# Bias rows fetched for each slot tile, and one product for router and shared up

## The chip, the cores and the metric

One core of one Trainium2 chip. TensorE (PE), VectorE (DVE), ScalarE (ACT), GpSimd (POOL) and SyncE (SP) each run their own instruction stream and meet at semaphores. The metric is the device time of the whole kernel in microseconds: before the change 2327.15 us, the median of three runs (2325.67 to 2327.96).

## The reference

```
xn = layernorm(x)                                  # x: 6250 x 512
x  = x + gnn(xn) + mix(xn)
   gnn: h = xn + segment_sum(xn[src], dst)         # 100000 edges
        relu(relu(h @ W1 + b1) @ W2 + b2)
   mix: q, k, v = xn @ w_qkv;  linear attention of 8 heads;  @ w_proj + b_proj
x2 = layernorm(x)
y  = gelu(x2 @ Ws1 + bs1) @ Ws2 + bs2              # shared unit, 512 -> 256 -> 512
for bank in (sp, fq):                              # 8 experts each, 512 -> 256 -> 512
   logits = x2 @ Wr + br;  e = argmax;  gate = softmax(logits)[e]
   slot = place of the row within its expert, kept below 5120
   y += gate * (gelu(x2 @ W1[e] + b1[e]) @ W2[e] + b2[e])
out = x + y
```

All data are f32. The change touches the shared unit's first product and its bias `bs1`, the two routers, and the experts' second bias `b2[e]`.

## The kernel before

Rows are worked in 49 tiles of 128 rows. The stages follow one another; within a stage each engine's stream is written out by hand, software-pipelined, and only semaphores order the engines.

*Edges and attention (0 to some 1170 us).* GpSimd gathers the source row of each edge (`rows_gather`, line 744) from a table of f16 pairs; TensorE sums them by a one-hot matrix (`segment`, line 1136); between these segments it computes queries, keys and attention. VectorE adds segments into `agg`, which lies in `arena` (a tile of SBUF; `work` is the other large one).

*Node stage (some 1170 to 1805 us).* The streams loop over the 49 tiles. In iteration t TensorE does, in order: `gin_up(t)` (W1, 16 matmuls of 128 columns), `router(t-2)` (4 matmuls of 16 columns, into bank 5), `shared_up(t-2)` (8 matmuls of 128 columns, weights as the stationary side, so that the units come out turned, into bank 6), `segment(WROWS+t+2)`, `turn_h(t+1)`, `gin_down(t)`, `place(t-2)` (ranks of the rows in their experts), `turn_xm(t-1)` and `shared_down(t-2)`. A f32 matmul stands as two records in the trace. ScalarE copies turned tiles out of bank 0 (`turned_hidden`, `turned_xm`), does the ReLU with its bias (line 950) and the GELU with bias `bs1_col` (`shared_gelu`, line 959, two halves). VectorE, in iteration t: `hidden(t+1)` (line 1693), `residual(t-1)` (1701 to 1714), `slots(t-3)`, `normed2(t-1)` (1719), `hots(t-2)` (1731 to 1737: logits plus bias, ranking), `keep_shared(t-3)` (1756: adds shared down into `agg`). GpSimd gathers, computes an inverse root (790), scatters the normed rows with their number to `slot_x`, sorted by expert and bank (`scatter`, 769), and adds `bs2` (796). SP loads the attention and input rows (580, 582), stores finished base rows (`base_store`, 588) and streams bank 0's expert weights into `arena` behind them.

The shared unit of the last seven tiles (`READY` = 42 on) is left to the end of the stage, where `turn_late`, `shared_up` and `shared_down` finish it while VectorE works out the routing. ScalarE and VectorE wait for the router's and the shared unit's weights before their first work in the loop; TensorE waits for them at t = 2.

*Between.* Once all ranks are known (`routed`), SP stores for each of the 16 experts a tile of empty rows behind its last row (lines 642 and 643: load an address, issue a store of 128 rows of 2052 bytes). It then stores the late gates (`gates_store(1)`, 128 x 9 pieces of 8 bytes), waits for all scatters and tails, and loads the first four slot tiles, seven base tiles and `b2_all[0]`, the second biases of the 8 experts of bank 0 copied to all 128 partitions (line 665, 2 MB).

*Expert stage (some 1855 us to the end).* 112 slot tiles, 56 for each bank, four buffers. For each tile j: SP loads its rows from `slot_x` (652); TensorE turns them (1051), does `expert_up(j)`, the next tile's turn and `expert_down(j-1)`; VectorE copies the expert's first weights (`up_weights(j+1)`, 1871), then `result(j-1)`: adds the bias row, picked out of `b2_all` by an address from a table, to the PSUM bank (1859), and multiplies by the gate and adds the gathered base row (1864). GpSimd, in one stream, gathers that base row by row numbers (`tokens_in`, 809) and scatters the result (`tokens_out`, 816), in the order in(k), out(k-1). Bank 0 reads `base_rows` and writes `half_rows`; bank 1 reads those and writes `out`, after all of bank 0's scatters. SP streams the weights of bank 1 in eight steps in the first 32 tiles of bank 0, and loads the bias table of bank 1 when the last down product of bank 0 is done.

## Time and profile before

| | |
|---|---|
| median of three runs | 2327.15 us |
| profiled execution | 2334.56 us, span 2332.8 us |
| TensorE busy | 2188.2 us, 94% of the span |
| VectorE, GpSimd, ScalarE busy | 1419.0 us, 1405.2 us, 564.4 us |
| chain that ended last, by engine | TensorE 87%, DMA 5%, GpSimd 2%, VectorE 2% |
| DMA moved | 505.37 MB, mean 217 GB/s |

Busy shares are means over stages with different limits, so the table only says where to look. The chain is followed back from the last instruction: each step goes to what released it. A wait in brackets in a timeline is the engine's idle time ahead of the instruction, and what ended it. Matmul ends are modelled: the step from one group's start to the next one's is a better price than the busy time of a group.

### The profile page before, as it was taken

The page shows a single profiled execution, that of the slowest core. Times are in us where ns is not written, and L with a number is a line of the kernel's source. Part 1 is how long each engine was busy: PE and PEld are TensorE (multiplying, and loading weights), DVE is VectorE, ACT ScalarE, POOL GpSimd, SP SyncE. Part 2 cuts the span into 40 slices and gives each one's busy share as a digit, 9 for nine tenths or more (in the row PEclk, how much of TensorE's full clock was granted, in tenths as well). Part 3 has the DMA queues.
Part 4 walks back from the last instruction along what each step waited for, and adds up shares of the span by engine and source line. Part 5 has one row for each costly group of instructions (what it writes and reads, how often), then busy time and mean ns, then how long its engine had stood idle before and what let it go on. Part 6 is the DMA issues. An engine that isn't in the chain of part 4 may idle for free.

```text
span 2332.8 us, 36610 instructions
## 1 busy us (share of the span) xinstructions
PE 2188.2 (94%) x10376; PEld 1330.7 (57%) x10377; DVE 1419.0 (61%) x2842; ACT 564.4 (24%) x1314; POOL 1405.2 (60%) x1364
## 2 busy tenths in 40 slices
PE   0599999999999999999989999999999689999998
PEld 0244444444444444444457777777777567776776
DVE  8566666666777776666645556655556445554555
ACT  6522222222111111111222222222222223232332
POOL 5677777777777777777734444444444145554555
PEclk7799999999999999999999999999999899999999
DMA  9788888888888878888774443444445777765554
GB/s 360 273 296 270 263 271 254 261 262 254 259 282 277 282 251 284 268 262 265 229 180 139 148 138 126 139 132 140 133 121 109 153 251 229 209 184 175 201 190 145
DMA packets 230265, 505.37 MB, mean 217 GB/s; under 512 B 51094, under 2 KB 59798, under 8 KB 229872
## 3 DMA queue, kind: packets, MB, share of 16 engines
q0 software_dynamic: 96416, 282.27, 39.2%
q1 hardware_dynamic: 133712, 221.42, 29.8%
q8 instruction: 69, 1.13, 0.2%
q14 instruction: 68, 0.56, 0.1%
HBM read 409.20 MB, written 128.12 MB: 230 GB/s over the span
## 4 chain that ended last, share of the span: by engine, by line
PE 87%; DMA 5%; POOL 2%; issue 2%; DVE 2%; ACT 1%; SPq 1%; DVEq 0%; POOLq 0%; ACTq 0%
PE bank L1057 58%; PE bank L1136 15%; PE bank L1178 7%; PE bank L1051 5%; DMA work<-base_rows,work 2%; POOL work L744 1%; DVE work L1428 1%; ACT arena L849 1%; DMA work<-xn_pair,edge_src 1%; ACT work L842 1%; DMA slot_x<-work 1%; DMA arena<-in_x_dram 1%; DMA work<-in_L_ffn_b_sp_dram 0%; POOL half_rows L816 0%; SPq L642 0%
## 5 line engine op out<-in xcount | busy, mean ns | idle before, releaser
L744 POOL DMA_INDIRECT work<-xn_pair,edge_src x882 | 926.1, 1050 | 282.6 <-issue 242.4
L1057 PE MATMUL bank<-arena,work 128*128 128x512 f32 (+1 forms) x2212 | 1017.5, 597 | 23.8 <-ACT work L842 21.1
L1057 PEld LDWEIGHTS bank<-arena,work 128*128 128x128 f32 x2212 | 401.6, 191 | 417.6 <-issue 365.3
L1465 DVE TENSOR_TENSOR arena<-bank,arena 128x512 f32 x392 | 270.3, 690 | 305.0 <-PE bank L1136 291.3
L1136 PE MATMUL bank<-work 128*128 128x512 f16 x1764 | 437.7, 379 | 13.6 <-issue 7.3
L842 ACT ACTIVATE work<-bank 128x512 f32<-128x512 f32 x368 | 214.3, 596 | 475.3 <-PE bank L1051 465.0
L1136 PEld LDWEIGHTS bank<-work 128*128 128x128 f16 x1764 | 171.4, 98 | 256.4 <-issue 127.7
L1057 PEld LDWEIGHTS bank<-work 128*128 128x128 f32 x2184 | 268.9, 195 | 77.7 <-issue 66.8
L1057 PEld LDWEIGHTS bank<-work,arena 128*128 128x128 f32 x2384 | 277.5, 192 | 28.3 <-issue 22.6
L1057 PE MATMUL bank<-work,arena 128*128 128x128 f32 x2384 | 286.4, 276 | 5.8 <-ACT work L842 5.0
L1057 PE MATMUL bank<-work 128*128 128x128 f32 (+1 forms) x2184 | 271.2, 274 | 21.7 <-DVE work L1871 19.2
L1051 PE MATMUL bank<-ident,work 128*128 128x128 f32 x1268 | 192.8, 275 | 14.1 <-DMA work<-slot_x 12.4
L790 POOL TENSOR_TENSOR work<-work,minus_half 128x1 f32<-128x1 f32 x49 | 27.8, 566 | 287.8 <-DVE work L1714 287.8
L1453 DVE TENSOR_TENSOR work<-node,edge_node 128x256 f16<-128x256 f16 x441 | 183.1, 417 | 0.0
L1051 PEld LDWEIGHTS bank<-ident,work 128*128 128x128 f32 x1268 | 151.9, 142 | 46.8 <-issue 16.3
L1178 PE MATMUL bank<-work 128*128 128x512 f32 x392 | 176.2, 592 | 0.0
L1015 ACT ACTIVATE work<-bank,work 128x128 f32<-128x128 f32 x224 | 70.1, 363 | 306.7 <-PE bank L1057 306.6
L769 POOL DMA_INDIRECT slot_x<-work x98 | 101.0, 1030 | 55.1 <-DVE work L1719 32.6
L816 POOL DMA_INDIRECT half_rows<-work x56 | 59.6, 1064 | 98.5 <-DVE work L1864 70.5
L1178 PEld LDWEIGHTS bank<-work 128*128 128x128 f32 x392 | 74.4, 190 | 77.5 <-issue 70.3
L1871 DVE COPY work<-arena 128x1024 f32 x112 | 77.8, 696 | 60.8 <-issue 32.1
L950 ACT ACTIVATE work<-bank,b_col 128x128 f32<-128x128 f32 x196 | 55.9, 368 | 231.4 <-PE bank L1057 221.0
(168 smaller groups left out, 1581.2 us busy)
## 6 DMA issues: line engine op xcount, KB each, us to landing
work<-slot_x SPq DMA_DIRECT2D x112, 256.5 KB, 3.2
work<-xn_pair SPq DMA_DIRECT2D x95, 256.0 KB, 4.9
work<-xn_pair,edge_src POOLq DMA_INDIRECT x882, 4.5
q_rows<-work SPq DMA_DIRECT2D x49, 256.0 KB, 3.7
k_rows<-work SPq DMA_DIRECT2D x49, 256.0 KB, 3.6
work<-k_rows SPq DMA_DIRECT2D x49, 256.0 KB, 4.2
work<-q_rows SPq DMA_DIRECT2D x49, 256.0 KB, 4.4
att_rows<-work SPq DMA_DIRECT2D x49, 256.0 KB, 4.0
```

The lines of the kernel that those rows point to most:

```text
L744: pool.indirect_dma_start(out=to, out_offset=None, in_=xn_pair[:, :], in_offset=bass.IndirectOffsetOnAxis(ap=index, axis=0), bounds_check= ...
L769: pool.indirect_dma_start(out=slot_x[:, :], out_offset=bass.IndirectOffsetOnAxis(ap=slot_now[:, 2 * k + b:2 * k + b + 1], axis=0), in_=sta ...
L816: pool.indirect_dma_start(out=to[:, :], out_offset=bass.IndirectOffsetOnAxis(ap=token_now[k], axis=0), in_=o_in[k][:, 0:n], in_offset=None ...
L842: return act.activation(to, of, ACT.Copy, **kw)
L1015: act.activation(he_t[k % 2][:, m, :], bank[2 + k % 2][:, m * P:(m + 1) * P], ACT.Gelu, bias=columns[:, bass.ds(at + m, 1)]).then_inc(e_ac ...
L1051: last = pe.transpose(to[:, c * P:(c + 1) * P], tile[:, c * P:(c + 1) * P], ident[:, :])
L1057: last = pe.matmul(to, s, m, start=c == 0, stop=c == len(stationary) - 1)
L1136: last = pe.matmul(to, pick[:, u, h, :], rows[:, 2 * at + h, half * D:(half + 1) * D], start=h + half == 0, stop=h + half == 2)
L1178: last = pe.matmul(bank[c][:, :], k_in[n % K_BUFS][:, c * P:(c + 1) * P], xn_tile[(REST + n) % 2], start=n == 0, stop=True, skip_group_che ...
L1453: dve.tensor_tensor(pick[:, w % RING], repeat(node16[:, :], 2), spread(edge_node[:, w, :], P), ALU.is_equal).then_inc(pick_ready, 1)
L1465: dve.tensor_tensor(to, bank[4 + w % SEG_BANKS][:, :], to, ALU.add).then_inc(seg_added, 1)
L1871: dve.tensor_copy(w1_now[k % 2].rearrange("p a b -> p (a b)"), arena[:, bass.ds(at, KC * FF)]).then_inc(w_set, 1)
```

## The change

What it does, in the order of the diff:

- `up_sb` holds, for each of four row blocks, 256 columns of shared up weights and the 16 router columns beside them. For tiles below 42 `router(t)` is one product with the turned rows as the stationary side and 272 moving columns, into bank 6; for later tiles it takes the last 16 columns alone. `shared_up` is gone for tiles below 42.
- VectorE adds the bias row `bs1_row` to the 256 columns, ScalarE does the GELU in one instruction in place, TensorE turns the two halves into bank 5 (`turn_hs`, after `place`), ScalarE copies them (`turned_hs`). `shared_down`, `keep_shared` and `base_store` come one tile later.
- The late tiles keep the old form (`late_up`, `late_gelu`) with another order: `shared_down` of the tile before stands between a turn and its up product.
- The waits of ScalarE and VectorE for weights move from before the loop to t = 1 and t = 2; `turn_h(0)` goes ahead of a segment, and the first segment of the stage waits for fewer additions.
- Of the 16 tail stores SP issues eight, with the addresses loaded together; GpSimd issues eight as indirect stores behind its last scatter. `gates_store(1)` follows the first slot and bias loads, and SP waits for all base stores before bank 1's weights.
- `b2_all` is gone. For each slot tile SP loads the expert's bias row from DRAM to all 128 partitions (`b2_load`, 256 KB, four buffers, two tiles ahead, released by `e_own`). VectorE's `result` waits for it and needs no address.

```diff
-        ws1_sb = part(arena, AGG, [KC, FF])
+        up_sb = part(arena, AGG, [KC, FF + EE])
+        bs1_row = part(work, 12432, [FF])
+        hs = part(work, 16064, [FF])
-        b2_all = [part(work, 10624, [E * D]), part(arena, 0, [E * D])]
+        b2_now = [part(work, 13862 + 512 * k, [D]) for k in range(UNROLL)]
...
             sp.wait_ge(routed, 1)
-            for n in range(EE):
-                at = sp.value_load(tail_at[0:1, n:n + 1], min_val=0, max_val=BANKS * BANK_SLOTS - P)
+            for at in nc.values_load_multi_w_load_instructions(
+                    tail_at[0:1, 0:E], engines=[mybir.EngineType.SP], min_val=0, max_val=BANKS * BANK_SLOTS - P)[1]:
                 sp.dma_start(slot_x[bass.ds(at, P), :], no_token[:, :]).then_inc(zeros_stored, 16)
-            gates_store(1)
...
+            def b2_load(j, k, b):
+                at = sp.value_load(bias2_at[0:1, bass.ds(j, 1)], min_val=0, max_val=(E - 1) * D)
+                of = (b2_sp, b2_fq)[b].rearrange("e d -> (e d)")
+                sp.dma_start(b2_now[k], row(of[bass.ds(at, D)])).then_inc(b2_landed[k], 16)
...
                     hold(token_ready, j + 1)
                     slot_load(j + UNROLL, k)
+                    hold(e_own, j - 1)
+                    b2_load(j + 2, (k + 2) % UNROLL, 1 if k >= 2 and isinstance(g, int) and g == BANK_TURNS - 1 else b)
             for k in range(UNROLL):
                 slot_load(k, k)
+            for j in range(2):
+                b2_load(j, j, 0)
+            gates_store(1)
             for t in range(READY, TILES):
                 base_store(t)
-            sp.dma_start(b2_all[0], row(b2_sp.rearrange("e d -> (e d)"))).then_inc(b2_landed, 16)
+            sp.wait_ge(base_stored, 16 * TILES)
...
-            sp.wait_ge(e_down, BANK_TILES)
-            sp.dma_start(b2_all[1], row(b2_fq.rearrange("e d -> (e d)"))).then_inc(b2_landed, 16)
...
+            pool.wait_ge(routed, 1)
+            for n in range(E, EE):
+                pool.indirect_dma_start(
+                    out=slot_x[:, :], out_offset=bass.IndirectOffsetOnAxis(ap=tail_at[:, n:n + 1], axis=0),
+                    in_=no_token[:, :], in_offset=None, bounds_check=last_slot, oob_is_err=False
+                ).then_inc(tails_stored, 16)
...
             def shared_gelu(t):
-                act.wait_ge(sh_up, t + 1)
+                act.wait_ge(up_biased, HS_FROM + t + 1)
+                act.activation(hs, hs, ACT.Gelu).then_inc(sh_act, 1)
+
+            def turned_hs(t):
+                act.wait_ge(hs_turned, HS_FROM + t + 1)
                 if t >= 2:
                     act.wait_ge(sh_down, t - 1)
+                copy(hs_t[t % 2].rearrange("p a b -> p (a b)"), bank[5][:, 0:FF]).then_inc(hs_kept, 1)
...
             turned_hidden(0)
             act.wait_ge(w1_landed, 16 * 2)
-            act.wait_ge(ws_landed, 16 * 4)
-            act.wait_ge(consts, ROUTE_CONSTS)
             for t in range(TILES):
+                if 3 <= t < READY + 3:
+                    turned_hs(t - 3)
                 if t >= 2:
                     turned_xm(t - 2)
                 relu(t)
+                if t == 1:
+                    act.wait_ge(consts, ROUTE_CONSTS)
+                if t == 2:
+                    act.wait_ge(ws_landed, 16 * 5)
...
             def router(t):
-                product(bank[5][:, 0:EE], [xm_t[:, c, :] for c in range(KC)],
-                        [wr_sb[:, c, :] for c in range(KC)]).then_inc(lg_done, 1)
+                pe.wait_ge(up_biased, HS_FROM + min(t, READY))
+                of = 0 if t < READY else FF
+                product(bank[6][:, of:FF + EE], [xm_t[:, c, :] for c in range(KC)],
+                        [up_sb[:, c, of:] for c in range(KC)]).then_inc(lg_done, 1)
+
+            def turn_hs(t):
+                pe.wait_ge(sh_act, t + 1)
+                pe.wait_ge(hs_kept, HS_FROM + t)
+                turn(bank[5], hs, FC).then_inc(hs_turned, 1)
...
             segment(WROWS)
+            turn_h(0)
             segment(WROWS + 1)
-            turn_h(0)
...
                 if t >= 2:
                     router(t - 2)
-                if 2 <= t < READY + 2:
-                    shared_up(t - 2)
...
                 if t >= 2:
                     place(t - 2)
+                if 2 <= t < READY + 2:
+                    turn_hs(t - 2)
                 if t >= 1:
                     turn_xm(t - 1)
-                if 2 <= t < READY + 2:
-                    shared_down(t - 2)
+                if 3 <= t < READY + 3:
+                    shared_down(t - 3)
...
-                dve.tensor_tensor(lg, bank[5][:, 0:EE], br_row, ALU.add).then_inc(lg_ready, 1)
+                dve.tensor_tensor(lg, bank[6][:, FF:FF + EE], br_row, ALU.add).then_inc(lg_ready, 1)
+                if t < READY:
+                    if t >= 1:
+                        dve.wait_ge(hs_turned, HS_FROM + t)
+                    dve.tensor_tensor(hs, bank[6][:, 0:FF], bs1_row, ALU.add).then_inc(up_biased, 1)
...
             def result(g, k, b):
-                at = dve.value_load(bias2_at[0:1, bass.ds(j, 1)], min_val=0, max_val=(E - 1) * D)
                 dve.wait_ge(e_down, j + 1)
+                dve.wait_ge(b2_landed[k % UNROLL], g * 16 + (B2_FROM[k % UNROLL] + 16 * (k // UNROLL + 1)))
-                dve.tensor_tensor(ye[k % 2], bank[6 + k % 2][:, :], b2_all[b][:, bass.ds(at, D)], ALU.add
+                dve.tensor_tensor(ye[k % 2], bank[6 + k % 2][:, :], b2_now[k % UNROLL], ALU.add
```

## Rows read from the trace of the kernel before

**Rows 1.** Stretch; busy us of PE, PEld, DVE, ACT, POOL; PE clock, DMA share, GB/s.

```profile
1260.00:1700.00 440.00, 440.00 (x2733) 327.27 (x2733) 263.57 (x667) 101.81 (x302) 200.37 (x201) 1.00 0.43 138
```

**Rows 2.** Timeline of one tile of the node stage: start, us, engine, line, operation.

```profile
1404.71 0.96 PE L1057 MATMUL bank<-work 128*128 128x16 f32 x8
...
1405.53 2.03 PE L1057 MATMUL bank<-work,arena 128*128 128x128 f32 x16
...
1406.13 1.30 DVE L1734 TENSOR_TENSOR work<-work 128x16 f32<-128x16 f32 x1
...
1407.39 1.03 PE L1136 MATMUL bank<-work 128*128 128x512 f16 x4
...
1407.60 0.62 ACT L959 ACTIVATE work<-bank,work 128x128 f32<-128x128 f32 x2 [1.54 <-PE bank L1057]
...
1407.98 0.68 DVE L1756 TENSOR_TENSOR arena<-bank,arena 128x512 f32<-128x512 f32 x1
...
1408.69 3.60 PE L1057 MATMUL bank<-arena,work 128*128 128x512 f32 x8
```

**Rows 3.** Timeline where the node stage begins.

```profile
1176.62 3.81 PE L1057 MATMUL bank<-work,arena 128*128 128x128 f32 x32 [0.78 <-ACT work L842]
...
1186.86 1.14 ACT L950 ACTIVATE work<-bank,b_col 128x128 f32<-128x128 f32 x4 [10.38 <-DMA arena<-in_L_ffn_bs_dram]
...
1188.14 5.74 PE L1057 MATMUL bank<-arena,work 128*128 128x512 f32 x8 [2.32 <-ACT work L950]
```

**Rows 4.** Timeline from the end of the node stage to the first experts.

```profile
1822.24 17.90 SPq L643 DMA_DIRECT2D slot_x<-work  x16
...
1823.19 2.05 PE L1057 MATMUL bank<-work,arena 128*128 128x128 f32 x16 [0.69 <-ACT work L842]
...
1855.71 1.09 PE L1051 MATMUL bank<-ident,work 128*128 128x128 f32 x4 [12.35 <-DMA work<-slot_x]
...
1870.72 1.04 POOL L809 DMA_INDIRECT work<-base_rows,work  x1 [46.38 <-issue]
...
1875.95 3.78 PE L1057 MATMUL bank<-work 128*128 128x128 f32 x16 [8.98 <-DVE work L1871]
```

**Rows 5.** DMA of 1822 to 1852 us: packets, MB, share of the 16 engines.

```profile
q1 hardware_dynamic: 3472, 4.21, 91.1%
```

**Rows 6.** DMA of 1900 to 2000 us: queues; an issue's count, KB, landing time.

```profile
q1 hardware_dynamic: 8245, 12.57, 41.7%
q0 software_dynamic: 3706, 11.35, 34.8%
...
work<-base_rows,work POOLq DMA_INDIRECT x24, 4.7
```

**Rows 7.** The same of 2000 to 2100 us.

```profile
q0 software_dynamic: 4170, 12.52, 34.7%
q1 hardware_dynamic: 3600, 6.57, 30.0%
...
work<-base_rows,work POOLq DMA_INDIRECT x26, 3.9
```

**Rows 8.** Chain of waits in the first bank: start, us, what held it.

```profile
1900.52 0.44 PE bank L1051 x4
1900.96 3.50 PE bank L1057 x20
...
1909.87 1.02 POOL half_rows L816
1911.20 4.17 DMA work<-base_rows,work
...
1917.11 1.03 POOL half_rows L816
1918.44 6.63 DMA work<-base_rows,work
```

**Rows 9.** Timeline where bank 1 begins.

```profile
2111.10 3.38 PE L1057 MATMUL bank<-work 128*128 128x128 f32 x16 [4.83 <-DVE work L1871]
```

More of the change, by code:

```diff
@@ L110 @@
 assert SLOT_TILES <= P and BANK_TILES % UNROLL == 0 and READY % 2 == 0
-assert EE * REGION % P == 0 and BANK_TILES == TILES + E - 1
+assert UNROLL == K_BUFS and EE * REGION % P == 0 and BANK_TILES == TILES + E - 1
 class Steps:
@@ L270, in gps_layer @@
         x_in = [part(work, 14886 + 512 * k, [D]) for k in range(X_BUFS)]
-        b2_row = part(arena, AGG + 3 * KC * D, [D])
-        wr_sb = part(work, 12800, [KC, EE])
+        b2_row = part(arena, AGG + UP_W + FC * D + 2 * KC * D, [D])
         br_row = part(work, 12864, [EE])
@@ L277, in gps_layer @@
         logits = part(work, 10112, [TILES * EE])
-        ws1_sb = part(arena, AGG, [KC, FF])
-        ws2_sb = part(arena, AGG + KC * FF, [FC, D])
-        bs2_row = part(arena, AGG + 3 * KC * D + D, [D])
-        less = part(arena, AGG + 3 * KC * D + 2 * D, [TB, E])
+        up_sb = part(arena, AGG, [KC, FF + EE])
+        ws2_sb = part(arena, AGG + UP_W, [FC, D])
+        bs2_row = part(arena, AGG + UP_W + FC * D + 2 * KC * D + D, [D])
+        less = part(arena, AGG + UP_W + FC * D + 2 * KC * D + 2 * D, [TB, E])
+        bs1_row = part(work, 12432, [FF])
+        hs = part(work, 16064, [FF])
         rs_all = part(work, 13042, [TILES])
@@ L322, in gps_layer @@
         he_t = [part(work, 7704 + 256 * k, [FC, P]) for k in range(2)]
-        ye = [part(work, 9600 + 512 * k, [D]) for k in range(2)]
+        ye = [part(work, 11920 + 512 * k, [D]) for k in range(2)]
         o_in = [part(work, at, [BASE]) for at in (3090, 5690, 5690 + BASE, 5690 + 2 * BASE)]
-        b2_all = [part(work, 10624, [E * D]), part(arena, 0, [E * D])]
+        b2_now = [part(work, 13862 + 512 * k, [D]) for k in range(UNROLL)]
         bank = [ctx.enter_context(nc.psum_tensor(f"bank{k}", [P, D], F32)) for k in range(8)]
@@ L630, in _ @@
                     rest_load(t + X_BUFS)
-                done = t - 2
+                done = t - 3
                 if 0 <= done < READY:
@@ L992, in _ @@
                 turned_late(t)
-                shared_gelu(t)
+            for t in (READY, READY + 1):
+                late_gelu(t)
             turned_xm(TILES - 1)
@@ L1283, in place, with late_up @@
                 pe.matmul(bank[3][:, 0:EE], ones16[:, :], taken, start=False, stop=True).then_inc(place_done, 1)
-            def shared_up(t):
-                if t < READY:
-                    to, of = bank[6], xm_t
-                    pe.wait_ge(sh_act, FC * t)
-                else:
-                    to, of = bank[LATE_UP[(t - READY) % 2]], late_t(t)
-                    pe.wait_ge(xm_t_ready, turns_of(t, late=True))
-                    pe.wait_ge(sh_act, FC * (t - (t > READY)))
+            def late_up(t):
+                late = t - READY
+                pe.wait_ge(xm_t_ready, turns_of(t, late=True))
+                pe.wait_ge(sh_act, READY + FC * (late - (late > 0)))
+                pe.wait_ge(hs_kept, HS_FROM + READY)
+                to = bank[LATE_UP[late % 2]]
                 for m in range(FC):
                     last = product(to[:, m * P:(m + 1) * P],
-                                   [ws1_sb[:, n, m * P:(m + 1) * P] for n in range(KC)], [of[:, n, :] for n in range(KC)])
+                                   [up_sb[:, n, m * P:(m + 1) * P] for n in range(KC)],
+                                   [late_t(t)[:, n, :] for n in range(KC)])
                 last.then_inc(sh_up, 1)
@@ L1299, in shared_down @@
                 late = t - READY
-                pe.wait_ge(sh_act, t * FC + FC)
+                if late < 0:
+                    pe.wait_ge(hs_kept, HS_FROM + t + 1)
+                else:
+                    pe.wait_ge(sh_act, READY + FC * (late + 1))
                 pe.wait_ge(shared_added, t if late < 0 else READY if late < len(LATE_DOWN) else t - len(LATE_DOWN) + 1)
@@ L1787, in _ @@
                     hidden(t + 1)
+                if t == 1:
+                    dve.wait_ge(w2_landed, 32)
+                    for k in range(ATT_BUFS):
+                        dve.wait_ge(att_stored[k], 16 * len(range(k, TILES, ATT_BUFS)))
+                if t == 2:
+                    dve.wait_ge(wr_landed, 16 * 4)
+                    dve.wait_ge(ws_landed, 16 * 5)
+                    dve.wait_ge(consts, ROUTE_CONSTS)
                 if t >= 1:
```

82 lines of the change are left out of this document (45 added, 37 removed).

## The prediction

> **What bounds the kernel now.** I read the page's shares first, then busy time by stretches, then the chain of waits, then the timeline of one period of each late stage, and the DMA view last. In the first 1170 us nothing is edited; I leave them out. From there TensorE sets the pace, but not everywhere in the same way.
>
> In the node stage (1188 to 1805 us) it is full: 440.00 us busy in 440 at full granted clock, with the DMA engines at 0.43 [rows 1]. There every us of TensorE work is a us of the kernel, as long as no other engine becomes late. Ahead of it is a hole: the first up product (1176.62 to 1180.4) is followed by a ReLU only at 1186.86, behind a bias load, and the down product starts at 1188.14 and takes 5.74 us, at the lower clock, where the same group takes 3.60 [rows 2, 3]. Behind it are two holes: TensorE waits 12.35 us for the first slot tile, which itself waits for the tail stores (16 of them, issued over 17.90 us), and then 8.98 us for VectorE, which waits for a bias table of 2 MB [rows 4]. A third, 4.83 us, is where bank 1 waits for its own table [rows 9].
>
> In the expert stage the chain is TensorE's at first, 0.44 us of turns and 3.50 of products a tile [rows 8], so 3.94 a tile. From 1909 us it runs through GpSimd's scatter, the next gather's landing and back: 1909.87 to 1917.11 is 7.24 us for two tiles, with 4.17 us of it the DMA; the next one has 6.63 us of DMA [rows 8]. So such a cycle is 3.07 us of instructions and handovers, plus the landing L. Two tiles cost TensorE 7.88: the gather is hidden up to L = 4.8 us. Its median is 4.7 while the weights of bank 1 are streamed in and 3.9 after that [rows 6, 7]. That margin is what the change spends.
>
> **Part 1: router and shared up joined (42 tiles).** Now the router takes 0.82 us (1404.71 to 1405.53) and shared up 1.86 (to 1407.39), 2.68 together [rows 2]. The new product has 4 matmuls of 272 columns, 8 records. Sixteen records of 128 columns step by 1.86/16 = 0.116 us; eight of 512 take 3.60, of which the last 0.17 is the drain that the shared-up row shows too (2.03 busy, 1.86 to the next), so 0.429 each. Between them 272 columns give 0.116 + 144/384 x 0.313 = 0.233, times 8 = 1.87. The two extra transposes are half of a group of four that takes 0.44 in the chain [rows 8]: 0.22. Saved: 2.68 - 1.87 - 0.22 = 0.59 us, times 42 = 25 us. Bounds: 16 (0.25 a record, 0.3 for the turns) and 27 (0.227 a record).
>
> What is added lies beside TensorE, in this order: VectorE adds 256 columns of bias (between the 128x16 operations' tenths and 0.68 for 512 columns, so about 0.4), ScalarE makes one GELU of 256 columns (the two halves now take 0.62 for the pair), then TensorE turns it. Between the joined product's end and the turn stand segment, turn of h and gin down: 0.87 + 0.43 (from 1407.39 to 1408.69 together 1.30) + 3.43 = 4.7 us. VectorE's one hazard is seen: a 128x16 product took 1.30 us while GpSimd's bias addition ran [rows 2]. With it the units are ready after 0.2 + 0.17 + 1.3 + 0.4 + 0.5 = 2.6 us. Cover is left: 2 us. Queued behind the GELU on ScalarE is the copy of turned h, which TensorE wants only at the turn of xm, 5 us on. Behind the addition on VectorE are the ranking and then `hidden`; VectorE is busy 264 of 440 us [rows 1]. The copy of turned units waits for a turn of the tile before. I take the added waits at nothing; if the cover were gone each 0.1 us late would cost 4.2 us.
>
> **Part 2: the start of the node stage.** ScalarE and VectorE no longer wait for the shared weights and router rows before their first ReLU and second `hidden`. turn_h(0) goes ahead of a segment and the first segment waits for fewer additions: about 1.8 us earlier. Then the up product runs 1174.8 to 1178.6, `segment` and a turn 1.3 us, gin down from 1179.9 to 1183.4, against 1193.7 before (1188.14 + 5.74 less the drain) [rows 3]: 10 us. The loads have landed by about 1188, and TensorE's wait for them is at its third tile (1196). If that wait or the input rows that load behind the pad stores bite, 6 remain; at most 11. Its added load (1 KB a partition) is on SP's queue, half a us; `base_store` one tile later changes no wait of TensorE's.
>
> **Part 3: end of the node stage and the tails.** In the last tiles a turn is now followed by shared down instead of the wait of 0.69 us for ScalarE's copy [rows 4]. That is worth 1 us up to `routed` and 2 after it. What counts is the tail stores. SP took 1.1 us for each, load of the address included; now it loads eight addresses at once and issues eight at some 0.4, GpSimd eight at 1.3. But the DMA engines were 91.1% busy over these 30 us [rows 5]: 437 engine-us for 4.21 MB, about 0.19 us a row of 2052 bytes after the gates' small ones. The issue alone wasn't the limit. By the same price 2048 rows are 24 us and the first slot load would gain 5; if GpSimd's eight run at its queue's price in the second half of bank 0 (34.7% of 1600 engine-us for 12.52 MB, 0.09 a row [rows 7]), 18 us, and it gains 12. I take 8, TensorE's earlier end included.
>
> The Trainium skill says, in "DMA: Bandwidth & Descriptors", section "Issuing engines are not separate DMA queues", that transfers from several engines run on the same 16 DMA engines, so that issuing on two saves only sequencer time. By that the gain is at the lower end, 5, and the sum below 3 us smaller; the row's 91.1% speaks for it.
>
> **Part 4: bias rows of each tile in place of the tables.** TensorE no longer waits for the 2 MB. But the next wait stands close: VectorE's first result needs the gathered base row, whose gather GpSimd issued at 1870.72, after all base stores [rows 4]. These now come behind four slot loads, two bias rows and the gates, about 2 us later in SP's queue, with less traffic beside them. VectorE's weight copy for tile 3 is queued behind that result; it came about 30 us after the first slot load's issue and will come 28.5 after it: gain 1.5 us (between -4 and 5). SP's new wait for the base stores holds the first weights and slot load 4, wanted later. At bank 1 GpSimd waits for the last scatter of bank 0 anyway: landing, gather, addition give about 2 us of the 4.83 back (0 to 4) [rows 9].
>
> The price is DMA: 112 loads of 256 KB for two of 2 MB, one a tile: 262 KB per 3.94 us, 67 GB/s on the 239 that the two queues move with the weights (23.92 MB in 100 us) and the 191 after [rows 6, 7]. In the second half of bank 0 SP's queue spent 480 engine-us for 6.57 MB, 0.15 us a row, in the first 667 for 12.57; less the slot rows' part the weights cost about 0.07 for 2 KB [rows 6, 7]. A bias row of aligned 2 KB is nearest the weights; I take 0.09, 12 engine-us a tile: 0.18 of the engines (0.15 to 0.30). Busy goes from 0.77 to 0.95 with the weights and from 0.65 to 0.83 after. A load is issued when a result's addition is done, so it meets the gather. Where bank 1's weights came in, the rise of 0.12 was worth 0.8 us of L. I take +0.7 to +1: with the weights a cycle becomes 8.9 on the mean instead of 8.2, 16 cycles, +11 us; after, L is 4.6 to 4.8, nearly hidden, +1; bank 1, less loaded, none. Together +12, between 2 and 70. VectorE's address load that goes (off the path) is nothing.
>
> **Sum.** -25 - 10 - 8 - 1.5 - 2 + 12 = -34.5 us. The profiled execution was 2334.56 us (span 2332.80 and 1.76 around it), 7.4 above the runs' median of 2327.15. So 2300.1 on its own scale, 2292.6 on the median's; I say 2292.5.
>
> **Rivals.**
> *Contention wins (slower).* A bias row costs what a slot row costs, 0.15, or 0.30 of the engines. Then the weights' half is at its limit, L is 7 to 8, a cycle 11 us: 16 cycles x 2.8 more = +45; after, L 6, a cycle 9.1, 12 x 1.2 = +14; bank 1 +3. Against -46.5 of gains that is +15: 2343. It turns slower once L stays above 7 with the weights and near 6 after them. For: cycles already at the limit [rows 8]. Against: a rise of 0.12 in load gave only 0.8 us. The Trainium skill's same page, "Latency and other measured facts", has memory latency at 0.2 us on average and 2 at high load; by its 1.8 us the weights' half would cost 25 us and the rest 11, and the time would be 2317.
> *Bias rows are free.* They hide in the gaps and L stays: 2280. For: the engines are at 0.65 for half of the bank; against: that each row lands beside a gather.
> *The joined product doesn't pay.* The units come late (addition and GELU slip behind gin down), and the turn stalls TensorE by 0.6 us a tile: 2318. Against it the 2 us of cover.
> *The start stalls again*, on loads behind the pad stores, and the tails gain nothing: 2309.
>
> **Chances.** Forecast 0.47; free rows 0.22; start and tails void 0.11; joined product void 0.07; contention by the page's latency 0.05; contention wins 0.08. Within 0.2% of before (4.7 us, about what a measurement of this kernel can tell from no change) lie 0.04 of the last but two and the last but one; so faster 0.88, same 0.04, slower 0.08. Range 2269 to 2318: it holds the forecast, free rows, void start and tails, and the joined product void.
>
> **What would show it.** Right: the node stage's period 0.59 us shorter with TensorE still without idle; gin down of tile 0 near 1180; the first slot tile turned near 1845; no wait for a bias row at VectorE; gather landings near 5.5 in the weights' half. Wrong: a TensorE wait for ScalarE in each tile; landings above 7; a bias load landing in over 8 us; tail stores that still land at 1850.

## The result, and the profile after

After the change the kernel takes 2313.24 us (median of 16 runs, 2297.15 to 2326.01); the kernel before takes 2328.29 (16 runs, 2322.56 to 2330.84). The ratio is 0.9933 [0.9916, 0.9951], which is 15.6 us of 2328.29; the medians differ by 15.0. The forecast was a gain of 34.5. The sign is right and the time lies in the range, but more than half of the expected gain is missing.

One thing must be known before the profile is read. The new kernel's 16 executions spread over 29 us, the old one's 16 over 8, and the profiled one took 2297.31 us, among the shortest. What it shows is the new kernel at its best. The search is for what happens in the others, so a second execution (`again`) is read beside it further down.

Busy time by stretches, columns as in [rows 1]. First the kernel after: the node stage, the gathers of bank 0, those of bank 1. Then, behind the dots, the kernel before: the gathers of bank 0 and of bank 1.

```profile
1260.00:1700.00 440.00, 440.00 (x2372) 307.17 (x2371) 240.99 (x732) 113.10 (x315) 208.34 (x210) 1.00 0.45 143
1831.00:2062.00 231.00, 216.22 (x1275) 161.02 (x1274) 114.02 (x161) 68.86 (x214) 115.41 (x109) 0.98 0.86 274
2073.00:2289.00 216.00, 212.89 (x1276) 160.29 (x1274) 114.88 (x162) 64.28 (x213) 114.56 (x110) 0.99 0.75 242
...
1871.00:2098.00 227.00, 216.65 (x1296) 162.95 (x1297) 116.22 (x163) 66.89 (x216) 115.40 (x109) 0.98 0.71 217
2112.00:2326.00 214.00, 214.00 (x1293) 161.72 (x1293) 114.98 (x162) 64.59 (x214) 113.84 (x109) 1.00 0.55 180
```

The node stage is as full as in [rows 1]. In the expert stage the DMA engines went from 0.71 of their time to 0.86 in bank 0, and from 0.55 to 0.75 in bank 1. TensorE still loses some 15 us of 231 in bank 0, where it lost 10 of 227 before, although a stage that held its pace would lose none.

One period of the node stage, after (timeline; TensorE, VectorE and ScalarE rows only):

```profile
1395.32 3.73 PE L1095 MATMUL bank<-work,arena 128*128 128x128 f32 x32
...
1398.89 2.00 PE L1095 MATMUL bank<-arena,work 128*128 128x272 f32 x8
...
1400.73 1.03 PE L1175 MATMUL bank<-work 128*128 128x512 f16 x4
...
1401.02 0.41 DVE L1783 TENSOR_TENSOR work<-bank,work 128x256 f32<-128x256 f32 x1
...
1401.47 0.42 ACT L980 ACTIVATE work<-work 128x256 f32<-128x256 f32 x1 [1.23 <-DVE work L1783]
...
1405.52 0.85 PE L1089 MATMUL bank<-ident,work 128*128 128x128 f32 x6
```

Where [rows 2] has eight matmuls of 16 columns and sixteen of 128, 2.68 us to the segment, there is one group of 272 columns: 1398.89 to 1400.73, 1.84 us. Bias and GELU are done at 1401.89 and the turn that wants them starts at 1405.52, so 3.6 us of cover were left. The next up product starts at 1407.93, 12.61 us after this one; before, from one down product to the next (1395.46 to 1408.69), the period was 13.23.

The start of the node stage, after, which answers [rows 3]:

```profile
1179.51 1.14 ACT L975 ACTIVATE work<-bank,b_col 128x128 f32<-128x128 f32 x4 [4.05 <-PE bank L1095]
...
1180.79 3.67 PE L1095 MATMUL bank<-arena,work 128*128 128x512 f32 x8
...
1184.30 3.73 PE L1095 MATMUL bank<-work,arena 128*128 128x128 f32 x32
```

The ReLU now waits for TensorE and not for a bias load, and the down product takes 3.67 us instead of 5.74. The granted clock, 0.50 of full speed from 1186 to 1190 in the kernel before (the lower level), behind a stretch in which TensorE was busy 1.56 of 7 us, is 1.00 here. The next up product starts at 1184.30, where it was 1193.72: 9.4 us.

From the node stage to the experts, after, which answers [rows 4]:

```profile
1785.24 0.17 PE L1329 MATMUL bank<-work,ones 128*128 128x16 f16 x1
...
1789.81 0.97 POOL L821 DMA_INDIRECT slot_x<-work  x1 [0.30 <-issue]
...
1790.58 5.21 SPq L650 DMA_DIRECT2D slot_x<-work  x8
...
1814.45 3.72 SPq L659 DMA_DIRECT2D work<-slot_x  x4
...
1817.24 1.08 PE L1089 MATMUL bank<-ident,work 128*128 128x128 f32 x4 [10.69 <-DMA work<-slot_x]
```

The rank product of the last tile ends the routing. From there to the first slot load it was 32.7 us before (1820.08 to 1852.79) and is 29.2 now (1785.24 to 1814.45). The DMA view of this stretch of the kernel after (the share of the 16 engines in 40 slices of 0.8 us, in tenths; then the tail stores' count, size and landing):

```profile
DMA  2700053448999799994996899999999988400005
...
slot_x<-work SPq DMA_DIRECT2D x8, 256.5 KB, 10.3
...
slot_x<-work POOLq DMA_INDIRECT x11, 13.1
```

It begins at 1784. In the slices from 1785.6 to 1791 they are at 0 to 5 tenths, since SP issues nothing while it loads eight addresses: its first tail store comes 5.3 us after the rank product, where it was 2.2 [rows 4]. Then they are nearly full until 1811.

DMA in bank 0, after (packets, MB and share; then the issues), against [rows 6] and [rows 7]:

```profile
q1 hardware_dynamic: 22407, 37.57, 53.6%
q0 software_dynamic: 8640, 25.78, 31.9%
...
work<-in_L_ffn_b_sp_dram SPq DMA_DIRECT2D x54, 256.0 KB, 4.2
...
work<-base_rows,work POOLq DMA_INDIRECT x55, 4.6
```

SP's queue holds 53.6% where its mean over bank 0 was 37.4. The bias rows land in 4.2 us, two tiles ahead of their use. VectorE never waits for them. What they do is in the last line: the median gather takes 4.6 us over the whole bank, where it was 4.1.

Bank 1 begins so, after, which answers [rows 9]: a wait of 3.11 us instead of 4.83.

```profile
2077.51 3.12 PE L1095 MATMUL bank<-work 128*128 128x128 f32 x16 [3.11 <-DVE work L1927]
```

### The profile page after: what moved, and what is told of

Its sections match the earlier page's. It is cut to its first block and busy times, and to the rows that moved or that the text cites. A ratio compares the mean times of both kernels' runs of the same rounds, so it can differ in the third digit from the quotient of the medians.

```text
span 2295.6 us, 35991 instructions
## 1 busy us (share of the span) xinstructions
PE 2163.7 (94%) x9788; PEld 1289.7 (56%) x9789; DVE 1380.6 (60%) x2884; ACT 574.9 (25%) x1314; POOL 1413.1 (62%) x1372
## 3 DMA queue, kind: packets, MB, share of 16 engines
q1 hardware_dynamic: 148544, 244.62, 32.7%
## 5 line engine op out<-in xcount | busy, mean ns | idle before, releaser
L1095 PE MATMUL bank<-arena,work 128*128 128x512 f32 (+3 forms) x2604 | 1107.4, 563 | 23.5 <-ACT work L868 21.1
L1095 PEld LDWEIGHTS bank<-arena,work 128*128 128x128 f32 x2604 | 468.7, 191 | 426.5 <-issue 361.3
L868 ACT ACTIVATE work<-bank 128x512 f32<-128x512 f32 (+1 forms) x410 | 230.4, 575 | 440.9 <-PE bank L1089 427.9
L1095 PEld LDWEIGHTS bank<-work 128*128 128x128 f32 x1792 | 221.5, 196 | 77.3 <-issue 69.3
L1095 PE MATMUL bank<-work 128*128 128x128 f32 x1792 | 225.1, 280 | 19.7 <-DVE work L1927 17.6
L1089 PE MATMUL bank<-ident,work 128*128 128x128 f32 x1352 | 202.9, 276 | 14.9 <-DMA work<-slot_x 10.7
L1095 PEld LDWEIGHTS bank<-work,arena 128*128 128x128 f32 x1712 | 199.3, 192 | 24.0 <-issue 22.9
L1095 PE MATMUL bank<-work,arena 128*128 128x128 f32 x1712 | 200.4, 275 | 0.1
L1915 DVE TENSOR_TENSOR work<-bank,work 128x512 f32<-128x512 f32 x112 | 77.4, 691 | 146.7 <-PE bank L1095 146.6
L789 POOL DMA_INDIRECT slot_x<-work x98 | 101.0, 1030 | 53.5 <-DVE work L1767 32.1
L1920 DVE SCALAR_TENSOR_TENSOR work<-work 128x512 f32<-128x512 f32 x112 | 84.2, 752 | 58.3 <-DMA work<-base_rows,work 40.4
L1217 PEld LDWEIGHTS bank<-work 128*128 128x128 f32 x392 | 74.9, 191 | 78.1 <-issue 71.1
```

Of the source, the lines that this page charges most:

```text
L789: pool.indirect_dma_start(out=slot_x[:, :], out_offset=bass.IndirectOffsetOnAxis(ap=slot_now[:, 2 * k + b:2 * k + b + 1], axis=0), in_=sta ...
L868: return act.activation(to, of, ACT.Copy, **kw)
L1089: last = pe.transpose(to[:, c * P:(c + 1) * P], tile[:, c * P:(c + 1) * P], ident[:, :])
L1095: last = pe.matmul(to, s, m, start=c == 0, stop=c == len(stationary) - 1)
L1217: last = pe.matmul(bank[c][:, :], k_in[n % K_BUFS][:, c * P:(c + 1) * P], xn_tile[(REST + n) % 2], start=n == 0, stop=True, skip_group_che ...
L1915: dve.tensor_tensor(ye[k % 2], bank[6 + k % 2][:, :], b2_now[k % UNROLL], ALU.add).then_inc(e_own, 1)
```

## The experiments

Each kernel was timed against the kernel before on the same chip; there were three sets, on three chips. A kernel of one set is compared with one of another by its ratio only; 0.001 is 2.3 us.

**The change again, and three of its parts.** My theory was that the missing time sits in the bias rows. The rival was that the rest of the change gave less than its profile shows.

`again` is the change as it is.

> The changed kernel once more, unchanged. Its 16 executions lay between 2297 and 2326 us, those of before between 2323 and 2331; the profiled one was among the fastest. Theory A (the bias rows' traffic makes the loop gather, addition, scatter late now and then): again a spread of over 15 us, a median near 2313; the profile's loss, against the first one, lies between 1817 us and the end, with landings of base rows above 4.8 us in the median. Theory B (the spread comes from the tail stores or the start of the stage): the first slot tile's turn moves by the same amount as the total.

Measured: 2312.43 us, ratio 0.994 [0.9928, 0.9953], against 2327.62 before. The median repeats. The spread doesn't, in five executions: 2308.24 to 2316.91 is 8.7 us, where over 15 were expected. The profiled execution took 2308.24 us this time.

`table` is the change with the tables of biases back:

```diff
-        b2_now = [part(work, 13862 + 512 * k, [D]) for k in range(UNROLL)]
+        b2_all = [part(work, 10624, [E * D]), part(arena, 0, [E * D])]
...
-                dve.tensor_tensor(ye[k % 2], bank[6 + k % 2][:, :], b2_now[k % UNROLL], ALU.add
+                dve.tensor_tensor(ye[k % 2], bank[6 + k % 2][:, :], b2_all[b][:, bass.ds(at, D)], ALU.add
```

> The changed node stage, start, tails and orders, with the two bias tables kept as before (2 MB loaded behind the base stores, 2 MB at bank 1). Theory A: the spread shrinks to that of before (under 9 us) and the time is 2328 less 35 of node stage and start and 3 of tails, 2288 to 2294. Theory B: the spread stays, median near 2313.

Measured: 2293.92 us (2291.29 to 2295.32), 0.9854 [0.9839, 0.9868]. So the rows cost 18.5 us against the tables. The spread is 4 us, but in four executions, against 8.7 in the five of `again`, so it says little here.

`no_rows` loads the first four bias rows and uses them for all tiles:

```diff
-                    b2_load(j + 2, (k + 2) % UNROLL, 1 if k >= 2 and isinstance(g, int) and g == BANK_TURNS - 1 else b)
```

> The changed kernel, but only the first four bias rows are loaded and reused for all tiles (the other experts' second biases are left out). Theory A: no traffic of 28 MB, so a median of 2280 to 2287 and a small spread. Theory B: as the changed kernel, near 2313.

Measured: 2289.45 us, 0.9833 [0.982, 0.9845]. The loads themselves cost 2312.43 - 2289.45 = 23.0 us; everything else in the change is worth 2327.62 - 2289.45 = 38.2.

`rows_alone` is the kernel before with the bias rows, SP's wait for all base stores and nothing else (the same edit of `b2_load`, `turn_of_slots` and `result`):

```diff
-            sp.dma_start(b2_all[0], row(b2_sp.rearrange("e d -> (e d)"))).then_inc(b2_landed, 16)
+            for j in range(2):
+                b2_load(j, j, 0)
...
+                    hold(e_own, j - 1)
+                    b2_load(j + 2, (k + 2) % UNROLL, 1 if k >= 2 and isinstance(g, int) and g == BANK_TURNS - 1 else b)
```

> The kernel before with only the bias rows for each slot tile in place of the tables (no change to node stage or tails). Theory A: the two table waits go (some 4 us gained), the traffic costs some 20 us in the median: 2340 to 2350, spread over 15 us. Theory B: 2322 to 2328, spread as before.

Measured: 2350.96 us (2338.26 to 2361.59), 1.0106 [1.0074, 1.0138]. Alone, the rows make the kernel 23.3 us slower, and bring a spread of 23 us in six executions, where that of the kernel before was 6 in eleven. The rival is out: parts and rows add up (38.2 less 23.3 is 14.9; measured 15.2).

**What in the rows costs.** Three things were open: where it is lost, whether the weights' stream is needed for it, and whether 128 partitions reading one and the same row is the trouble.

`mixed` has the table in bank 0 and rows in bank 1 (edit against `table`):

```diff
+                    if b == 1 or k >= 2 and isinstance(g, int) and g == BANK_TURNS - 1:
+                        hold(e_own, j - 1)
+                        b2_load(j + 2, (k + 2) % UNROLL)
```

> The changed node stage with bias rows in bank 1 alone and the table of 2 MB kept for bank 0. Theory: the rows cost time only in bank 0, where two loops (GpSimd's gather to addition to scatter; scatter landing to ScalarE's copy of the next row numbers) are at their limit; bank 1 has slack and its rows only remove the wait for the table. So 1 to 5 us below the version with both tables (2293.9): 2289 to 2293, small spread. Rival (rows cost wherever they are): 2300 or more.

Measured: 2314.53 us (2300.23 to 2321.93), 0.9911 [0.9887, 0.9935]. I had bank 1 as the place with slack, and that is refuted. The gathers of this kernel (duration in ns, first and last start, of bank 0 and bank 1):

```profile
L835 POOL DMA_INDIRECT work<-base_rows,work x56: 1011/1017/1447, 1834.7 to 2059.8; - x56
L835 POOL DMA_INDIRECT work<-half_rows,work x56: 1009/1027/1586, 2070.1 to 2307.2; - x56
```

The 55 steps of TensorE's 3.94 us are 216.7 us. Bank 0, with a table, took 225.1 in spite of the weights; bank 1, with rows and without weights, 237.1, where in the kernel before it took 214.3 and in `after` 215.9. The same bank with rows: once nothing is lost, once 20 us. Of the seven profiled kernels with rows in bank 1 and this order of gathers and scatters it is the only one that loses time there (the other six took 214.3 to 217.8). It also keeps two of its four row buffers in `arena`, and nothing tests whether that matters.

`spread` lets each load of a bias row read 128 different rows of 2 KB of another array (so the bias added is wrong):

```diff
-                sp.dma_start(b2_now[k], row(of[bass.ds(at, D)])).then_inc(b2_landed[k], 16)
+                sp.dma_start(b2_now[k], q_rows[bass.ds(at, P), :]).then_inc(b2_landed[k], 16)
```

> The changed kernel, but each bias load reads 128 different rows of 2 KB of the query buffer in DRAM instead of one row 128 times (the second bias is left out so). Theory (traffic as such): unchanged, 2308 to 2318. Rival (128 reads of one DRAM row are slow): the landings fall by over 0.5 us and the time to 2300 or less.

Measured: 2310.4 us (2300.1 to 2320.51), 0.9894 [0.9876, 0.9912]. That is over half of the way from `no_rows` (0.9833) to `again` (0.994), with a spread of 20 us, so reading one row 128 times is not the main trouble. Nor did the landings of the gathers fall, as that rival has it: median 5.1 us. Whether the 0.0046 between it and `again` is real can't be said: the two were timed on different chips.

`no_stream` leaves out the loads of bank 1's weights (that bank works with what lies there):

```diff
-            weights_load(1, 0)
...
-                weights_load(1, e)
```

> The changed kernel without the loads of bank 1's expert weights in bank 0 (bank 1's products use what lies in SBUF). Theory (sum of both transfers pushes the loops over their limit): bank 0 runs at TensorE's pace, its gathers span some 220 us instead of 231 to 247, the time is 2280 to 2288. Rival (a bias row alone is enough): still over 2300.

Measured: 2314.98 us (2300.18 to 2333.3), 0.9933 [0.9908, 0.9958], the same as the full change. Rows without weights are enough: the 2280 to 2288 expected here is refuted, and with it the prediction's picture, in which the rows hurt almost only together with the weights. The traces show it too. The gathers of the last 24 tiles of bank 0 start behind the weights' last load (1984.5 in the kernel before, 1948.9 in `again`); in `no_stream` there are none. Kernel before, `again`, `no_stream`:

```profile
L809 POOL DMA_INDIRECT work<-base_rows,work x24: 1016/1016/1018, 2007.7 to 2098.3; - x24
...
L835 POOL DMA_INDIRECT work<-base_rows,work x24: 1012/1018/1599, 1971.8 to 2074.1; - x24
...
L833 POOL DMA_INDIRECT work<-base_rows,work x24: 1012/1017/1572, 1967.0 to 2066.8; - x24
```

These 23 steps took 90.6 us before, which is TensorE's pace, 102.3 in `again` and 99.8 in `no_stream`. The steps ahead of them took 137.0 us before and 144.9 in `again`.

`half` loads 256 of the 512 columns of each row:

```diff
-                sp.dma_start(b2_now[k], row(of[bass.ds(at, D)])).then_inc(b2_landed[k], 16)
+                sp.dma_start(b2_now[k][:, 0:D // 2], row(of[bass.ds(at, D // 2)])).then_inc(b2_landed[k], 16)
```

> The changed kernel, but only the first 256 columns of each bias row are loaded (the other half of the second bias is left out): the same number of DMA pieces, half the bytes. Theory of bytes: half of the cost of the rows (23 us against reused rows), 2299 to 2303. Rival (cost goes by the number of pieces): 2308 or more. If the cost is a threshold in the landing time: under 2295.

Measured: 2305.22 us (2301.68 to 2307.78), 0.9883 [0.9869, 0.9898], halfway between `no_rows` and the full rows. The cost goes with the bytes. The jump to under 2295, written down for a threshold in the landing time, did not come. A limit that each gather meets or misses by itself would need no such jump, but that is argued.

**Reading the slow stretches.** The execution of `again` lost its time in bank 0: its gathers went from 1826.9 to 2074.1, 247.2 us, against 231.4 in `after`. In bank 1 it lost nothing (216.3). Waits of `again` from 1827 to 2074 (who waits, for what: us in total, times, longest):

```profile
DVE work L1920 <- DMA work<-base_rows,work: 57.0, 30, 7.0
...
POOL half_rows L842 <- ACT work L868: 52.9, 14, 5.2
ACT work L868 <- DMA half_rows<-work: 49.4, 42, 4.2
```

In the profile of `after` these are 40.4, 15.3 and 33.9. The timeline of two turns of `again` in that bank:

```profile
1984.95 1.02 POOL L842 DMA_INDIRECT half_rows<-work  x1 [3.35 <-ACT work L868]
...
1985.13 2.05 PE L1095 MATMUL bank<-work 128*128 128x128 f32 x16 [0.36 <-DVE work L1927]
...
1986.28 1.44 POOL L835 DMA_INDIRECT work<-base_rows,work  x1 [0.30 <-issue]
...
1988.02 1.03 POOL L842 DMA_INDIRECT half_rows<-work  x1 [0.31 <-issue]
...
1989.35 1.02 POOL L835 DMA_INDIRECT work<-base_rows,work  x1 [0.30 <-issue]
...
1993.08 0.75 DVE L1920 SCALAR_TENSOR_TENSOR work<-work 128x512 f32<-128x512 f32 x1 [2.82 <-DMA work<-base_rows,work]
1993.93 0.20 ACT L868 ACTIVATE work<-work 128x1 int32<-128x1 f32 x1 [1.57 <-DMA half_rows<-work]
1994.02 0.69 DVE L1927 COPY work<-arena 128x1024 f32 x1 [0.18 <-issue]
...
1994.66 1.02 POOL L842 DMA_INDIRECT half_rows<-work  x1 [4.29 <-ACT work L868]
...
1994.85 2.05 PE L1095 MATMUL bank<-work 128*128 128x128 f32 x16 [1.58 <-DVE work L1927]
...
2003.60 1.03 POOL L842 DMA_INDIRECT half_rows<-work  x1 [3.77 <-ACT work L868]
```

This is the cycle of [rows 8], now as a steady state. GpSimd gathers at 1986.28; the rows are there 5.4 us after that issue ends, 6.8 after its start, which is the landing L as [rows 8] counts it; VectorE adds at 1993.08; GpSimd scatters at 1994.66, and only then comes its next gather, since in its stream in(k+2) stands behind out(k). The late scatters at 1984.95, 1994.66 and 2003.60 are 9.7 and 8.9 us apart, for two tiles, which cost TensorE 7.88. VectorE, in order too, makes the weight copy only behind the late addition, and TensorE pays 0.4 to 1.6 us for each pair. The profile puts the scatter's wait down to ScalarE, whose copy ended last; in the code (`tokens_out`) it waits for VectorE's addition alone, which ended 0.3 us earlier.

Beside this loop runs a second one, which the prediction did not have: the scatter of tile k must land (4.9 us here) before ScalarE copies the row numbers of tile k+4, and that tile's gather waits for them. It spans four tiles.

The theory is now this. The gather's landing must stay below 4.8 us on this two-tile loop [rows 8]; the rows lift the median from 3.8 (`table`, bank 0) to 4.6 (`after`), 4.8 (`again`), 5.1 (`spread`) and 5.2 (`rows_alone`, `no_stream`), and whether an execution stays above the limit for long differs from one to the next.

These medians are poor witnesses. The traces hold a landing time for only 14 of the 56 gathers in `table`, `after`, `again`, `half`, `no_stream` and `rows_alone`, those of one of the four buffers, and not the same one in each (28 in `spread`, 42 in the kernel before and in `rows_lag2`). Better is the time from the start of a gather that VectorE waited for to the start of its addition: in `again` 30 of 56, median 6.05 us, mostly every second tile. The cycle of [rows 8] gives 3.07 + 6.05 = 9.1 us for two tiles; the bank took 247.2/27.5 = 9.0. In the same way `after` has 8.5 against 8.4, `no_stream` 8.3 and 8.3, `half` 8.7 and 8.5, `rows_alone` 8.7 and 8.8, `spread` 9.1 and 8.9, bank 1 of `mixed` 8.8 and 8.6.

If the loop is the cause, a third tile in it, and no change of traffic, must give the time back. The rival is plain bandwidth: then a deeper queue changes nothing.

**One more tile between gather and scatter.** GpSimd's order becomes in(k), out(k-2), so a loop spans three tiles:

```diff
-                tokens_in(g0, 0, of)
-                for k in range(1, UNROLL):
+                for k in range(2):
+                    tokens_in(g0, k, of)
+                for k in range(2, UNROLL):
                     tokens_in(g0, k, of)
-                    tokens_out(g0, k - 1, to, last, n)
+                    tokens_out(g0, k - 2, to, last, n)
...
-                    tokens_in(g, 0, of)
-                    tokens_out(g - 1, UNROLL - 1, to, last, n)
-                    for k in range(1, UNROLL):
+                    for k in range(2):
+                        tokens_in(g, k, of)
+                        tokens_out(g - 1, UNROLL - 2 + k, to, last, n)
+                    for k in range(2, UNROLL):
                         tokens_in(g, k, of)
-                        tokens_out(g, k - 1, to, last, n)
+                        tokens_out(g, k - 2, to, last, n)
```

> The changed kernel with one order changed: in GpSimd's stream the scatter of a result stands behind the gather two tiles on, not behind the next one. Theory (the loop gather k, addition k, scatter k, gather k+2 takes two tiles' time plus what the landing is over 4.8 us; it locks in for long stretches): with three tiles to a loop, landings up to 8.7 us are hidden, so 2282 to 2292 and a spread under 8 us, bias rows included. Rival (ScalarE's wait for the landing of the scatter, or DMA throughput, sets the pace): still 2305 to 2320 with a spread over 12.

Measured, on the full change: 2287.38 us (2285.58 to 2290.37), 0.9818 [0.9801, 0.9836]. This is the fastest kernel of the study, 43 us below the kernel before of its set, and its spread is under 5 us. It reaches what `no_rows` reached without the loads. Its gathers (the same view as for `mixed`; the last line has the landing times of those of bank 0):

```profile
L835 POOL DMA_INDIRECT work<-base_rows,work x56: 999/1017/1637, 1831.5 to 2052.5; - x56
L835 POOL DMA_INDIRECT work<-half_rows,work x56: 1009/1026/1377, 2065.2 to 2278.3; - x56
...
DMA to landing us min/median/max: 3.1/5.5/7.6
```

The gathers of bank 0 land later in the median than in any kernel above, 5.5 us, and the bank takes 221.0 us, 4 above TensorE's pace. The waits of this bank:

```profile
ACT work L871 <- DMA half_rows<-work: 70.3, 50, 3.6
...
POOL work L835 <- ACT work L871: 41.0, 25, 3.0
...
DVE work L1923 <- DMA work<-base_rows,work: 8.2, 4, 6.8
```

VectorE waits for gathers only 8.2 us, where it was 57.0 in `again`, and the second loop now shows: ScalarE waits for scatters to land, the gathers wait for ScalarE, and with four tiles to cover it little of it reaches TensorE. Busy time of this kernel in bank 0 and bank 1:

```profile
1827.00:2055.00 228.00, 219.42 (x1306) 162.52 (x1305) 116.11 (x162) 71.95 (x220) 120.88 (x110) 0.99 0.87 281
2075.00:2280.00 205.00, 205.00 (x1247) 154.90 (x1246) 110.40 (x155) 62.96 (x208) 107.11 (x104) 1.00 0.77 250
```

The DMA engines are as busy in bank 0 as in `after` (0.87), and TensorE is 205.00 of 205 in bank 1. So the engines had room for the rows all along, and bandwidth is out as the cause. It was the landing time on a loop one tile too short.

The same edit on the kernel with tables and on the kernel before:

> The same order on the version with both bias tables (ratio to before 0.9854). Theory: bank 0 loses its 8 to 11 us over TensorE's 216.7, so 2 to 8 us below that version. Rival: no difference.

Measured: 2292.04 us, 0.9836 [0.9819, 0.9853], some 4 us better than `table`'s ratio; the intervals overlap.

> The same order alone, on the kernel before. Theory: 2 to 8 us faster than before. Rival: no difference.

Measured: 2326.51 us, 0.9983 [0.9973, 0.9993], 4 us faster than the kernel before. So the loop cost the old kernel 4 us and the new one 27: the edit takes the ratio from 0.9933 to 0.9818. With the longer loop the rows are no longer worse than the tables, 2287.38 against 2292.04 in one set.

**The tail stores.** `tails_sp` (on `table`) gives all sixteen back to SP, addresses in two batches:

```diff
-            for at in nc.values_load_multi_w_load_instructions(
-                    tail_at[0:1, 0:E], engines=[mybir.EngineType.SP], min_val=0, max_val=BANKS * BANK_SLOTS - P)[1]:
-                sp.dma_start(slot_x[bass.ds(at, P), :], no_token[:, :]).then_inc(zeros_stored, 16)
+            for half in range(BANKS):
+                for at in nc.values_load_multi_w_load_instructions(
+                        tail_at[0:1, half * E:(half + 1) * E], engines=[mybir.EngineType.SP], min_val=0,
+                        max_val=BANKS * BANK_SLOTS - P)[1]:
+                    sp.dma_start(slot_x[bass.ds(at, P), :], no_token[:, :]).then_inc(zeros_stored, 16)
...
-            for n in range(E, EE):
-                pool.indirect_dma_start(
```

> The version with both tables, but all 16 tail stores issued by SP (addresses loaded eight at a time), none by GpSimd. If the tails are bound by the DMA engines (they were full): as that version, ratio to before 0.985, within 3 us. If GpSimd's queue is faster for them: 4 us or more slower.

Measured: 2298.95 us, 0.9868 [0.985, 0.9886], against 0.9854 for `table`. The second issuing engine is worth 3 us or nothing. From the last rank product to the first slot load this kernel took 30.1 us; the ten profiled kernels with eight tails on each engine took 27.0 to 32.1.

## Why the prediction was wrong, and which parts held

*The joined product (forecast -25).* Right. 1.84 us for the group of 272 columns against 1.87 worked out, 0.62 us a period against 0.59; times 42 tiles that is 26 us. Its cover held: bias and GELU are ready 3.6 us before the turn.

*The start (-10).* Right: 9.4 us by [rows 3] and its answer. TensorE waits for no load in the first tiles.

*The tails and the end of the node stage (-8).* The mechanism was right, the term too large: 3.5 us in the profile shown (0.6 to 5.7 by the kernels with the same tails), and I had weighed 5 against 12 and taken a middle. [Rows 5] had spoken for 5. The Trainium skill says, in "DMA: Bandwidth & Descriptors", section "Issuing engines are not separate DMA queues", that a second issuing engine saves only sequencer time and no transfer; the trace agrees, with the engines near full from 1791 to 1811, and so do the ratios of `table` and `tails_sp`, 0.9854 and 0.9868, whose intervals overlap. What the prediction missed is the batch of address loads: it delays SP's first store by 3.2 us (5.34 us behind the rank product instead of 2.16), in which the DMA engines have little to do.

*The first table and bank 1's (-1.5 and -2).* The second gave 1.7 (4.83 to 3.11). The first can't be told from the noise: in the kernels with the new node stage and rows in bank 0 the first gather starts anywhere from 1826.9 to 1841.1.

*Together*, all but the rows was forecast at 46.5 and measured at 38.2 by `no_rows`. Some 4.5 of the 8 missing are the tails by the profile shown; the rest stays open.

*The bias rows (+12).* This is the step that failed: the term measures 23.0 us (`again` less `no_rows`), and 23.3 when the rows are added alone. It lies inside the bounds of 2 to 70. The loop was named correctly, cycle 3.07 + L with a limit of 4.8, and so was the price in DMA: SP's queue spent 11.5 engine-us more for each row in bank 0 of `after` (0.536 x 231 less 0.374 x 227, times 16, over 54 loads), against 12. What failed is the number of cycles that lose:

- *With the weights +11, after them +1, bank 1 none.* The first number is near: the first 32 tiles of bank 0 lost 8 us in `again` (144.9 less 137.0) and 6.5 in `rows_alone` (the cycle before was 137.0/16 = 8.6 us there, not the 8.2 taken). The second is the miss: the last 24 lost 12 us in `again`, 8 in `rows_alone` and 9 in `no_stream`, where no weights are loaded at all; in `after` they lost nothing. The third held in six of seven profiles; `mixed` lost 20 us in bank 1.
- *That a landing of 4.6 to 4.8 in the median is "nearly hidden".* The median of all gathers doesn't price the loop, since those that VectorE waits for land later: 6.05 us in `again`, 5.4 in `after`. With that L the predicted cycle comes out within 0.2 us for two tiles in all seven cases above.
- *That "landings near 5.5" were a sign to look for.* They are no sign without the loop: the median is 5.5 in `rows_lag2`, where almost nothing is lost.

What an execution loses also differs. Bank 0 took 231.4 us in `after` and 227.6 before, 4 us more; in `again` it took 247.2. No row of the kernel before shows how often that happens.

Of the rivals, *contention wins* (2343) had the right place, losses behind the weights too, and too high a price. Its sister, the latency of the Trainium skill ("DMA: Bandwidth & Descriptors", "Latency and other measured facts"), led the prediction to 1.8 us more of landing; measured in bank 0 is a rise of the median from 4.1 to between 4.6 and 5.2, so the traces don't show such a step. Yet its time, 2317, came out nearer than my own, by the wrong route. *Rows free* (2280) is near what `rows_lag2` reaches, 0.9818, but by another loop and not by gaps. *The start stalls again* is 2311 by its own terms (-34.5 + 10 + 8), not 2309.

What stays open: what starts and what ends a slow stretch, and why it lay in bank 0 in one kernel's execution and in bank 1 in another's. That it hangs on the two-tile loop is shown by `rows_lag2`; what tips an execution over is not. Nor does all of the difference between two profiles lie there: with the same code up to that point, the last rank product comes at 1781.9 us in `again` and at 1790.5 in `spread`, on another chip.

## What to carry to other kernels

When a change adds DMA traffic beside a gather that an in-order engine issues, don't ask first whether the DMA engines have room. Write down the loop from one gather through its landing and back to the next one, count the tiles it spans, and compare period with landing; where the margin is small (here 0.1 to 0.9 us by the median), try the loop a tile longer before adding the traffic. A median landing just below the limit hides the late gathers that the loop is made of. A spread of executions that grows from 8 to 29 us is a warning: one profile can be of a lucky one.

## What the runs showed of the hardware

- 128 reads of one 2 KB row were not clearly dearer than 128 reads of different rows: 0.9894 [0.9876, 0.9912] with different rows, 0.994 [0.9928, 0.9953] with the same one, on different chips.
- An indirect gather of 128 rows landed in a median of 3.8 us with the DMA engines at 0.69 busy (`table`, bank 0), in 4.6 to 4.8 at 0.83 to 0.86 (`after`, `again`), each from 14 gathers of one buffer, and in 5.5 at 0.87 with the scatter one tile later (`rows_lag2`, 42 gathers).
- Loading eight addresses ahead of eight stores makes the stores quick (5.21 us for the eight, where sixteen with a load each took 17.90 [rows 4]), and holds back the first one by 3.2 us. That this first issue, and not the last one, then sets the end of the stores is argued from the full engines behind it; no run tests it.
